# Second attention: the rotary step of a unit in two GpSimd instructions where there were four

## The chip, the cores and the metric

The kernel runs on one core of a Trainium2 chip. The metric is the device time of one execution in microseconds; lower is better. The engines of the core are TensorE (PE), VectorE (DVE), ScalarE (ACT), GpSimd (POOL) and SyncE (SP), which issues the transfers.

## The reference

The computation is a decoder of two layers over 4 sequences of 256 rows with 256 features. Each layer is an attention, a cross attention and a feed-forward part with experts, each followed by a residual sum and a normalisation. The change concerns the attention of the second layer. It has 16 heads of 128 features; the first 64 features of each head of the queries, of the local keys and of the compressed keys are rotated by position after they are normalised:

```python
def rmsnorm(x, w):
    return x * jax.lax.rsqrt(jnp.mean(x * x, axis=-1, keepdims=True) + EPS) * w

def apply_rope(x, pos):
    half = ROPE_DIM // 2
    ...
    cos, sin = (jnp.cos(ang), jnp.sin(ang))
    x1, x2, rest = (x[..., :half], x[..., half:ROPE_DIM], x[..., ROPE_DIM:])
    return jnp.concatenate([x1 * cos - x2 * sin, x1 * sin + x2 * cos, rest], axis=-1)
...
q = apply_rope(rmsnorm(q, qn_w), pos)
ck = apply_rope(rmsnorm(entries @ Wk + bk, kn_w), block_ends)
lk = apply_rope(rmsnorm((hidden_states @ Wlk + blk).reshape(Bq, Sq, NH, D).transpose(0, 2, 1, 3), kn_w), pos)
```

The scores of a query go to the 64 compressed keys (a softmax over the best 8) and to the local keys of its window of 128; both results are averaged.

## The kernel before

Each engine has one instruction stream, written by hand. The function `attn1` holds the second attention. Its work is cut into slots: `NTASK` = 24 slots for each of the 4 sequences, and a few to drain at the end. In a slot the loops of the five engines each run their part of several overlapping steps, in a fixed order; semaphores join them.

A unit is the projection of 128 rows to 4 heads (512 values a row). For each sequence there are 24 units: 8 of queries, 8 of local keys, 8 of values; the 16 of queries and keys are normalised and rotated. A unit of this kind passes through these steps:

- PE projects (L1907, `project`); DVE adds the bias on its way out of PSUM (L2210, `bias_in`; L2204 is the same for values).
- ACT squares (L2081), DVE sums the squares of each head (L2217) and forms the mean (L2219, `norm_in`), GpSimd raises to the power -1/2 (L2407, `unit_at`), DVE multiplies (L2226, `unit_normed`). The unit then lies in `qs`, one of three buffers.
- GpSimd rotates it (L1885 to L1889, `rotate`, called by `rotated_at` through `rotate_unit`). The tables `rope_q` and `rope_k` hold cosines and sines times the weights of the normalisation, folded once by DVE. Two buffers `rot` take the products.
- PE turns the four heads (L1932, `turn`), and ACT copies them to `qT` or `kT`.

Beside this, the heads of earlier units go through the scores (L2000 to L2002), maxima on DVE (L2273 to L2285), exponentials on ACT (L2137 to L2142), and a normalisation on DVE (L2292 to L2296). The softmax over the best 8 entries goes back and forth between GpSimd (L2442 `sparse_in`, L2447 `sparse_mid`, L2453 `sparse_out`), ACT (L2165) and DVE (L2301 to L2305 `sparse_sums`). The compressed keys of a sequence take a short rotation of their own, with one row of 64 in place of four (`entries_rotated`). In a slot, GpSimd's order is: rotation of the unit of the slot before, `sparse_mid`, the power of this slot's unit, `sparse_in`, `sparse_out`.

GpSimd executes in order. In `rotate`, a drain stands between the three multiplications and the addition that reads them. The steps of the first four units of the first sequence, and those of the first cross attention's inputs of the next part, already overlap the end of the stage ahead; both kernels have this alike.

## Time and profile before

| what | us |
|---|---|
| three runs, median | 1668.01 (1662.62 to 1670.38) |
| the profiled execution | 1668.67 |
| its span | 1666.6 |
| the second attention's loop within it | about 896 to 1392 |

The profile is of one execution. Busy time of an engine is the sum of the durations of its instructions; a chain of waits follows the last instruction back, at each step to whatever released it. Durations of single instructions come from the rows of a line or a stretch.

### The profile page before, as it was taken

What the parts mean: (1) busy time and instruction counts of PE and PEld (TensorE: products, weight loads), DVE (VectorE), ACT (ScalarE), POOL (GpSimd) and SP (SyncE); (2) the same over time, 40 slices, a digit from 0 to 9 for tenths busy, and PEclk for the clock granted to TensorE, in tenths of its full rate; (3) what the DMA queues carried; (4) which work ended last, traced back from release to release, by engine and by line L of the source; (5) the groups of instructions that cost most, each with busy time, mean ns of one, the idle gap of its engine ahead of it and who ended that gap; (6) DMA issues with size and microseconds to landing.
All of it is one profiled execution on the core that took longest, in us unless ns stands there. A gap on an engine that the chain in (4) does not pass through costs nothing. (4 is left out here: it accounts for less than half of the span.)

```text
span 1666.6 us, 23640 instructions
## 1 busy us (share of the span) xinstructions
PE 1531.9 (92%) x7335; PEld 1111.4 (67%) x7370; DVE 1063.0 (64%) x2782; ACT 772.2 (46%) x1900; POOL 781.7 (47%) x903
## 2 busy tenths in 40 slices
PE   7989789999999999999997889889899998999998
PEld 6888567787777777547464556556656667855646
DVE  4798567777787776633344777767767865743331
ACT  3556467777777777310122434434444444411110
POOL 4997346656566555201024657647746752210101
PEclk9999999999999999999999999999999999989999
DMA  8534852322332231510022000000000024000000
GB/s 301 185 159 178 331 227 102 127 105 73 133 123 100 102 127 45 229 57 1 1 90 64 1 1 1 1 1 1 1 1 1 1 106 149 1 1 1 13 1 13
DMA packets 38204, 131.35 MB, mean 79 GB/s; under 512 B 6240, under 2 KB 22880, under 8 KB 25664
## 3 DMA queue, kind: packets, MB, share of 16 engines
q1 hardware_dynamic: 38080, 129.85, 20.9%
q8 instruction: 60, 0.98, 0.2%
q14 instruction: 64, 0.52, 0.1%
HBM read 107.81 MB, written 22.02 MB: 78 GB/s over the span
## 5 line engine op out<-in xcount | busy, mean ns | idle before, releaser
L1907 PE MATMUL ps<-big,x_and_work 128*128 128x512 f32 x384 | 191.0, 622 | 0.0
L128 POOL TENSOR_TENSOR x_and_work<-x_and_work 128x512 f32<-128x512 f32 (+1 forms) x22 | 23.9, 1086 | 304.6 <-DVE x_and_work L120 304.0
L912 ACT ACTIVATE x_and_work<-ps 128x512 f32<-128x512 f32 (+1 forms) x68 | 40.6, 597 | 236.2 <-PE ps L802 236.2
L1711 POOL TENSOR_TENSOR x_and_work<-x_and_work 128x512 f32<-128x512 bf16 x64 | 74.2, 1159 | 142.2 <-DVE x_and_work L1754 142.2
L2407 POOL TENSOR_TENSOR big<-big,consts 128x4 f32<-128x4 f32 x64 | 65.7, 1027 | 150.4 <-DVE big L2219 146.5
L1028 DVE TENSOR_TENSOR x_and_work<-ps,x_and_work 128x512 f32<-128x512 f32 (+1 forms) x66 | 45.6, 691 | 139.4 <-PE ps L808 138.6
L1932 PE MATMUL ps<-consts,x_and_work 128*128 128x128 f32 x528 | 86.3, 286 | 50.5 <-POOL x_and_work L1889 26.3
L802 PE MATMUL ps<-x_and_work,side 128*128 128x512 f32 (+1 forms) x272 | 130.2, 601 | 0.0
L808 PE MATMUL ps<-x_and_work,side 128*128 128x512 f32 (+1 forms) x272 | 128.9, 596 | 0.0
L837 PE MATMUL ps<-big,x_and_work 128*128 128x256 f32 (+1 forms) x544 | 125.4, 384 | 0.0
L1326 PE MATMUL ps<-ring,xq 128*128 128x512 f32 x384 | 115.9, 432 | 5.2 <-ACT x_and_work L1468 5.2
L1932 PEld LDWEIGHTS ps<-consts,x_and_work 128*128 128x128 f32 x528 | 61.0, 144 | 88.3 <-POOL x_and_work L1889 43.7
L837 PEld LDWEIGHTS ps<-big,x_and_work 128*128 128x128 f32 (+1 forms) x544 | 100.5, 190 | 22.3 <-issue 10.3
L1907 PEld LDWEIGHTS ps<-big,x_and_work 128*128 128x128 f32 x384 | 74.3, 201 | 60.7 <-issue 51.1
L1691 POOL TENSOR_TENSOR x_and_work<-x_and_work,consts 128x4 f32<-128x4 f32 x88 | 89.2, 1018 | 36.7 <-DVE x_and_work L1575 32.2
L808 PEld LDWEIGHTS ps<-x_and_work,side 128*128 128x128 f32 (+1 forms) x272 | 51.4, 189 | 67.1 <-issue 67.1
L2137 ACT ACTIVATE x_and_work<-ps,big 128x128 f32<-128x128 f32 x64 | 23.3, 364 | 145.1 <-DVE big L2285 81.5
L1326 PEld LDWEIGHTS ps<-ring,xq 128*128 128x128 f32 x384 | 71.8, 194 | 25.1 <-ACT x_and_work L1468 10.7
L802 PEld LDWEIGHTS ps<-x_and_work,side 128*128 128x128 f32 (+1 forms) x272 | 50.2, 189 | 53.4 <-issue 51.3
L1583 DVE TENSOR_TENSOR x_and_work<-ps,x_and_work 128x512 f32<-128x512 f32 x88 | 60.5, 688 | 38.9 <-POOL x_and_work L1691 38.6
L1413 PE MATMUL ps<-wproj,cq 128*128 128x256 f32 x512 | 78.3, 295 | 2.1 <-POOL cq L1717 2.1
L1717 POOL TENSOR_TENSOR cq<-x_and_work 128x512 fp32r<-128x512 f32 x64 | 74.4, 1163 | 9.9 <-issue 7.8
(347 smaller groups left out, 4087.6 us busy)
## 6 DMA issues: line engine op xcount, KB each, us to landing
ring<-blocks SPq DMA_DIRECT2D x48, 1024.0 KB, 4.8
blocks<-ring SPq DMA_DIRECT2D x20, 1024.0 KB, 3.9
wproj<-blocks SPq DMA_DIRECT2D x8, 1024.0 KB, 19.2
side<-in_f_wg SPq DMA_DIRECT2D x2, 2112.0 KB, 11.2
side<-in_f_wu SPq DMA_DIRECT2D x2, 2112.0 KB, 14.7
big<-in_b_wproj SPq DMA_DIRECT2D x1, 4096.0 KB, 29.0
big<-in_f_wd SPq DMA_DIRECT2D x2, 2048.0 KB, 16.5
big<-in_b_wq SPq DMA_DIRECT2D x1, 2048.0 KB, 13.2
```

The source lines that it names most:

```text
L802: last = nc.tensor.matmul(ps[0:m, c % 2, :], wg[:, k, c * P:c * P + m], xT[:, k, :], start=k == 0, stop=k == HC - 1)
L808: last = nc.tensor.matmul(ps[0:m, 2 + c % 2, :], wu[:, k, c * P:c * P + m], xT[:, k, :], start=k == 0, stop=k == HC - 1)
L837: last = nc.tensor.matmul(ps[:, bank, (t - first) * H:(t - first + 1) * H], hT[c][0:m, t * P:(t + 1) * P], wd[0:m, c, :], start=c == 0, st ...
L1326: last = nc.tensor.matmul(bank, xq[:, j, k * S + t * P:k * S + (t + 1) * P], block[:, place % RING, part, k, :], start=k == part == 0, sto ...
L1413: last = nc.tensor.matmul(ps[:, 6, t * H:(t + 1) * H], cq[:, pair % 2, i, t * P:(t + 1) * P], wproj[:, c // 4, part, c % 4, :], start=Fals ...
L1583: nc.vector.tensor_tensor(qn[:, i % 2, :].rearrange("p (h d) -> p h d", h=HG), ps[:, BANK[n % 3], :].rearrange("p (h d) -> p h d", h=HG), ...
L1691: nc.gpsimd.tensor_tensor(rr[:, i % 2, :], ss[:, i % 2, :], g.minus_half[0:P, 0:HG], ALU.pow).then_inc(rr_ready, 1)
L1711: nc.gpsimd.tensor_tensor(sp[:, pair % 2, :], ybf[:, pair % 2, :], mbf[:, pair % 2, :], ALU.add)
L1717: nc.gpsimd.tensor_tensor(cq[:, pair % 2].rearrange("p a s -> p (a s)"), sp[:, pair % 2, :], mbf[:, pair % 2, :], ALU.subtract).then_inc(c ...
L1907: last = nc.tensor.matmul(ps[:, PJ_BANK[u % 2], :], xT[b % 2][:, c, t * P:(t + 1) * P], wt[:, c, cols], start=c == 0, stop=c == HC - 1)
L1932: last = nc.tensor.transpose(ps[:, BANK[n % 2], a * P:(a + 1) * P], tile, ident)
L2407: nc.gpsimd.tensor_tensor(rr[:, i % 2, :], ss[:, i % 2, :], g.minus_half[:, 0:HG], ALU.pow).then_inc(rr_ready, 1)
```

## The change

In `rotate`, `rows` is a unit as 4 heads of 128, of which the first 64 are used; `tables` are 128 values a row; `room` is the buffer of products. Before, one instruction multiplies the 64 features of each head by the cosines (256 elements), two instructions multiply the second half by minus the sines and the first half by the sines (128 elements each, written in exchanged places), and after a drain a fourth adds both products. Now one instruction multiplies the 64 features twice, with the cosines and with the sines (512 elements; the input is read twice through a repeated outer dimension). After the drain, the addition reads the second product with its two halves exchanged, by a step of -32 elements. For that the table holds the sines in the order sin, -sin, and the weights folded into it are no longer exchanged.

```diff
     def rotate(eng, rows, tables, room, heads):
-        a, c = (room[:, i, 0:heads * 64].rearrange("p (h d) -> p h d", h=heads) for i in range(2))
-
-        def table(lo, hi):
-            return tables[:, lo:hi].unsqueeze(1).to_broadcast([P, heads, hi - lo])
-
-        eng.tensor_tensor(a, rows[:, :, 0:64], table(0, 64), ALU.mult)
-        eng.tensor_tensor(c[:, :, 0:32], rows[:, :, 32:64], table(64, 96), ALU.mult)
-        eng.tensor_tensor(c[:, :, 32:64], rows[:, :, 0:32], table(96, 128), ALU.mult)
+
+        both = room[:, :, 0:heads * 64].rearrange("p i (h d) -> p i h d", h=heads)
+        eng.tensor_tensor(both, rows[:, :, 0:64].unsqueeze(1).to_broadcast([P, 2, heads, 64]),
+                          tables.rearrange("p (i d) -> p i d", i=2).unsqueeze(2).to_broadcast([P, 2, heads, 64]),
+                          ALU.mult)
         eng.drain()
-        return eng.tensor_tensor(rows[:, :, 0:64], a, c, ALU.add)
+        a, c = (both[:, i].rearrange("p h (k d) -> p h k d", k=2) for i in range(2))
+        return eng.tensor_tensor(rows[:, :, 0:64].rearrange("p h (k d) -> p h k d", k=2), a, c[:, :, ::-1, :],
+                                 ALU.add)
...
-    z["rope"] = np.concatenate([cos, cos, -sin, sin], 1).astype(np.float32).reshape(3, P, P).transpose(1, 0, 2)
+    z["rope"] = np.concatenate([cos, cos, sin, -sin], 1).astype(np.float32).reshape(3, P, P).transpose(1, 0, 2)
...
-        gains.append(np.concatenate([a[:64], a[32:64], a[:32]]))
+        gains.append(np.concatenate([a[:64], a[:64]]))
```

GpSimd's stream in the loop, two units in a row, before (`x_and_work` holds the units and the products, `side` the tables, `big` the means and factors):

```order
L2407 TENSOR_TENSOR big<-big,consts 128x4
L1885 TENSOR_TENSOR x_and_work<-x_and_work,side 128x256
L1886 TENSOR_TENSOR x_and_work<-x_and_work,side 128x4x32
L1887 TENSOR_TENSOR x_and_work<-x_and_work,side 128x4x32
L1889 TENSOR_TENSOR x_and_work<-x_and_work 128x4x64
L2407 TENSOR_TENSOR big<-big,consts 128x4
L2453 TENSOR_TENSOR x_and_work<-x_and_work,big 128x256
L1885 TENSOR_TENSOR x_and_work<-x_and_work,side 128x256
L1886 TENSOR_TENSOR x_and_work<-x_and_work,side 128x4x32
```

Another piece of the same loop on GpSimd in the changed kernel, also two units (below the edit, a line number is one less than before):

```order
L1882 TENSOR_TENSOR x_and_work<-x_and_work,side 128x512
L1887 TENSOR_TENSOR x_and_work<-x_and_work 128x4x64
L2446 TENSOR_TENSOR x_and_work<-x_and_work 128x256
L2406 TENSOR_TENSOR big<-big,consts 128x4
L1882 TENSOR_TENSOR x_and_work<-x_and_work,side 128x512
L1887 TENSOR_TENSOR x_and_work<-x_and_work 128x4x64
L2452 TENSOR_TENSOR x_and_work<-x_and_work,big 128x256
```

The three multiplications have become one (L1882); nothing else changes its place.

The short rotation of the compressed entries, GpSimd before:

```order
L2407 TENSOR_TENSOR big<-big,consts 128x4
L1885 TENSOR_TENSOR x_and_work<-big,side 128x64
L1886 TENSOR_TENSOR x_and_work<-big,side 128x32
L1887 TENSOR_TENSOR x_and_work<-big,side 128x32
L1889 TENSOR_TENSOR big<-x_and_work 128x64
L1885 TENSOR_TENSOR x_and_work<-x_and_work,side 128x256
```

And now:

```order
L2406 TENSOR_TENSOR big<-big,consts 128x4
L1882 TENSOR_TENSOR x_and_work<-big,side 128x128
L1887 TENSOR_TENSOR big<-x_and_work 128x64
L1882 TENSOR_TENSOR x_and_work<-x_and_work,side 128x512
L1887 TENSOR_TENSOR x_and_work<-x_and_work 128x4x64
```

Here too four instructions have become two, in the same place.

## Rows read from the trace of the kernel before

**Rows 1.** The page: span, and each engine's busy us (share) xinstructions.

```profile
span 1666.6 us, 23640 instructions
...
PE 1531.9 (92%) x7335; PEld 1111.4 (67%) x7370; DVE 1063.0 (64%) x2782; ACT 772.2 (46%) x1900; POOL 781.7 (47%) x903
```

**Rows 2.** Loop of the attention: stretch, length, busy us PE PEld DVE ACT POOL, clock.

```profile
896.00:1392.00 496.00, 441.60 (x1841) 297.38 (x1870) 362.03 (x1247) 219.26 (x626) 302.51 (x458) 0.97 0.08 27
```

**Rows 3.** Waits from 1063.69 to 1190.51 us: us in total, times, longest.

```profile
PE ps L1932 <- POOL x_and_work L1889: 7.6, 5, 2.4
```

**Rows 4.** GpSimd's groups by form, rotation only: count | busy us, mean ns.

```profile
L1885 POOL TENSOR_TENSOR x_and_work<-x_and_work,side 128x256 f32<-128x256 f32 x64 | 46.7, 729 | 65.4 <-DVE x_and_work L2226 65.4
...
L1886 POOL TENSOR_TENSOR x_and_work<-x_and_work,side 128x128 f32<-128x128 f32 x64 | 29.2, 456 | 0.0
...
L1889 POOL TENSOR_TENSOR big<-x_and_work 128x64 f32<-128x64 f32 x4 | 1.3, 320 | 0.6
L1885 POOL TENSOR_TENSOR x_and_work<-big,side 128x64 f32<-128x64 f32 x4 | 1.3, 319 | 0.0
...
L1886 POOL TENSOR_TENSOR x_and_work<-big,side 128x32 f32<-128x32 f32 x4 | 1.0, 252 | 0.0
```

**Rows 5.** Three lines of GpSimd with 512 elements: ns min/median/max.

```profile
L2464 POOL TENSOR_TENSOR x_and_work<-x_and_work,side x4: 1269/1483/1697, 1004.2 to 1365.1; 128x512 f32<-128x512 f32 x4
...
L2924 POOL TENSOR_TENSOR x_and_work<-x_and_work,big x4: 1264/1268/1274, 1406.5 to 1461.4; 128x512 f32<-128x512 f32 x4
...
L131 POOL TENSOR_TENSOR x_and_work<-x_and_work,big x4: 1041/1042/1043, 1060.3 to 1405.5; 128x512 f32<-128x512 f32 x4
```

**Rows 6.** GpSimd in order of time, one rotation: start us, us.

```profile
1077.19 0.73 POOL L1885 TENSOR_TENSOR x_and_work<-x_and_work,side 128x256 f32<-128x256 f32 x1 [1.96 <-DVE x_and_work L2226]
1077.88 0.45 POOL L1886 TENSOR_TENSOR x_and_work<-x_and_work,side 128x128 f32<-128x128 f32 x1
1078.29 0.45 POOL L1887 TENSOR_TENSOR x_and_work<-x_and_work,side 128x128 f32<-128x128 f32 x1
1078.88 0.72 POOL L1889 TENSOR_TENSOR x_and_work<-x_and_work 128x256 f32<-128x256 f32 x1
```

**Rows 7.** VectorE in order of time, the same stretch.

```profile
1078.11 0.24 DVE L2303 TENSOR_SCALAR big<-big 128x4 f32<-128x4 f32 x1
...
1079.11 0.52 DVE L2292 TENSOR_SCALAR big<-big 128x2 f32<-128x2 f32 x1
```

**Rows 8.** Pieces of the chain of waits: start us, us, engine, line (POOLq: the sequencer).

```profile
907.50 0.48 DVE big L2219
...
921.15 0.76 POOLq L1888
...
952.07 0.56 DVE big L2292
...
998.61 0.26 POOLq L1888
...
1301.57 0.58 DVE big L2292
...
1349.47 0.48 DVE big L2219
...
1358.76 0.77 POOLq L1888
```

**Rows 9.** TensorE: two stretches with granted clock, then two waits in order of time.

```profile
920.00:924.00 4.00, 3.53 (x9) 0.57 0.00 0
...
1241.00:1244.50 3.50, 3.44 (x9) 0.53 0.00 0
...
1098.18 0.65 PE L1932 MATMUL ps<-consts,x_and_work 128*128 128x128 f32 x4 [1.65 <-POOL x_and_work L1889]
1114.13 2.19 PE L1932 MATMUL ps<-consts,x_and_work 128*128 128x128 f32 x9 [1.95 <-POOL x_and_work L1889]
```

**Rows 10.** VectorE, the line of the mean of squares: ns min/median/max.

```profile
L2219 DVE TENSOR_SCALAR big<-big x64: 169/170/476, 856.5 to 1355.6; 128x4 f32<-128x4 f32 x64
```

## The prediction, made before the changed kernel had run

> **What bounds the kernel now.** I read the page first, then the stretch in which the edited lines run, then the chain of waits there. The profiled execution took 1668.67 us; its span is 1666.6 us, in which TensorE is busy for 92% and GpSimd for 47% [rows 1]. By these totals GpSimd bounds nothing. The rotation, however, runs only in the second attention. Its main loop lies between about 896 and 1392 us, and there TensorE is busy for 441.6 of 496 us, VectorE for 362.0 and GpSimd for 302.5 [rows 2]. No engine is full, so the stage is held by hand-overs between engines. The waits of one turn of it (1063.7 to 1190.5 us, the second of the four batch entries) show TensorE idle for 7.6 us in five waits that the rotation's last instruction ends [rows 3]; what waits is the transpose of the rotated unit. The chain of waits tells what of the rotation sets the end: it passes through the rotation of a 256-element unit 17 times, the first at 921 us and the last at 1359 us, and three times through the short rotation of the compressed entries [rows 8].
>
> **What a rotation costs before and after.** Before: L1885, L1886, L1887, a drain and L1889. A typical one starts at 1077.19 us and its last instruction, 0.72 us long, starts at 1078.88 us, so 2.41 us in all; 0.14 us lie between the end of L1887 (1078.74 us) and the start of the add [rows 6]. After: one multiplication of 512 elements, the same drain, one add of 256 elements. The add keeps its 0.72 us, if its reversed second operand costs nothing.
>
> The 512-element multiplication is not in this trace. Its price follows from the four multiplications that are: 64 elements take 319 ns, 256 take 729 ns, 128 take 456 ns and 32 take 252 ns [rows 4]. From 64 to 256 that is 410 ns for 192 elements, 2.14 ns each; one row of 64 and four rows of 64 lie on the same line as one and four rows of 32, so rows as such cost nothing. 729 + 256 x 2.14 gives 1277 ns. The nearest row of the same size is L2924, 512 floats plus a second operand that is repeated over an outer dimension: 1264 to 1274 ns [rows 5]. I take 1.27 us. The lower bound is L131 with 1.041 us, where the second operand is one value per inner row; the upper bound is L2464, which has the same form as L2924 and took 1.483 us in the median and 1.697 us at most [rows 5]. The new rotation is then 1.27 + 0.14 + 0.72 = 2.13 us, 0.28 us less. The short one goes from 319 + 2 x 252 + 320 ns plus the gap to 456 + 320 ns plus the gap [rows 4]; since instructions overlap by some 0.04 us, it saves about 0.21 us.
>
> **Where the 0.28 us reach the end.** First, the rotations on the chain: 17 x 0.28 + 3 x 0.21 = 5.4 us.
>
> Second, VectorE. Small VectorE instructions are stretched when they meet a GpSimd instruction. L2219, the mean of squares of the next unit, takes 170 ns in the median and up to 476 ns [rows 10]; L2292 takes 0.52 us at 1079.11 us, ending at 1079.63 us, just after L1889 ended at 1079.60 us [rows 6, 7]. So they are held until the add is over. On the chain there are 22 such L2219, the first at 907.50 us and the last at 1349.47 us, 13 of them with about 0.30 us over the free duration and nine with 0.14 to 0.23 us; and five such L2292 of 0.52 to 0.58 us, the first at 952.07 us and the last at 1301.57 us [rows 8]. Free, L2292 takes no longer than L2219, since it is the same operation on two values in place of four. The add ends 0.28 us earlier, so each gives back the smaller of its excess and 0.28 us: 13 x 0.28 + 1.8 + 5 x 0.28 = 6.8 us. Past that L2219 is itself ready, and the path through ScalarE's squares is next late; an even shorter rotation would gain little there.
>
> Third, what the longer instruction takes back. At present VectorE can slip in where L1885 ends and L1886 ends. L2303, a step of the second softmax of a pair of heads, begins at 1078.11 us and is over at 1078.35 us, just after L1886 ends at 1078.33 us [rows 6, 7]. With one multiplication from 1077.19 to 1078.46 us it would end at about 1078.48 us, 0.13 us later. It runs 32 times, once for each pair of heads. I count each of the 17 that the chain holds as delayed so: 17 x 0.13 = 2.2 us go back.
>
> The Trainium skill, page "SBUF — State Buffer", section "SBUF: two separate sides", says that VectorE and GpSimd share one pair of ports, which whichever instruction started first keeps to its end, while the other blocks entirely. The ends of L2292 and L1889, 0.03 us apart, agree with it. The rule speaks against this change, since a VectorE instruction that comes just after the start of the new multiplication is held for 1.27 us and not for 0.73 us; if every L2303 on the chain came that early, the sum would lose 17 x 0.54 = 9 us in place of 2.2 us.
>
> Fourth, TensorE's clock. In seven stretches of the loop the granted clock is at its lower level, 1.2 GHz of 2.4; in the first of them it averages 0.57 over 4 us, in the last 0.53 over 3.5 us, so each loses about 1.7 us of full speed [rows 9]. They follow long waits for the rotation: the wait of 1.95 us at 1114 us is followed by one, a wait of 1.65 us at 1098 us is not [rows 9]. Three of the seven follow waits of 1.95 or 1.96 us, which 0.28 us would bring to about 1.67 us. I count half of these three: 1.5 x 1.7 = 2.5 us. This is the least certain term.
>
> Sum: 5.4 + 6.8 - 2.2 + 2.5 = 12.5 us off 1668.67 us gives 1656.2 us. The median of the three runs is 1668.01 us, 0.7 us below the profiled one, so I say **1655.5 us**. The new tables come from the same DMAs with the same bytes, and the three foldings of them on VectorE keep their size: no cost. The instruction stream of the other engines is unchanged. That 136 of GpSimd's 903 instructions go [rows 1] is no gain by itself, only through the terms above.
>
> **Rivals.** *The clock gives more or nothing.* If all seven slow stretches go, the fourth term is 11.9 us and the time 1646 us; if none goes, 1658 us. For it: six of the seven follow a wait for the transpose of a rotated unit, of which [rows 9] shows one. Against: two of them follow waits above 2.3 us, which remain above 2 us.
>
> *Part of the gain is eaten, no measurable change.* Either the multiplication with its third dimension or the add with its reversed rows costs more than the line says. With the multiplication at 1.34 us the rotation saves 0.21 us: the first two terms fall to 8.9 us, the third grows to 3.4 us, and the clock gives nothing: 1668.0 - 5.5 = 1662.5 us. For it: no row here shows a GpSimd operand with three dimensions or a negative step. Against: rows of 32 and of 64 lie on one line.
>
> *Slower.* The same mechanism from the point at which it decides. Let x be the surcharge of a rotation over 2.13 us. The first two terms lose 47x (20 passes of the chain and 27 held instructions), the third another 17x. 12.2 - 47x = 2.2 + 17x gives x = 0.16 us: a multiplication above 1.43 us, or one of 1.27 us with an add above 0.88 us, makes the kernel slower. At L2464's longest, 1.70 us, x is 0.43 us: 12.2 - 20.2 - 9.5 = -17.5, which gives 1685.5 us. For it: L2464's median of 1.48 us lies above that point. Against: L2924, without other work, takes 1.27 us.
>
> That the rotation isn't shortened at all is no case of its own: two instructions are gone for certain, and only their successor's price is open.
>
> **How the numbers follow.** Forecast (1651 to 1659) 0.46; more from the clock or a cheaper multiplication (below 1651) 0.16; partly eaten (1660 to 1676) 0.29; slower 0.09. About 0.5%, 8.3 us, is what a measurement of this kernel can tell from no change, so faster means below 1659.7 us and slower above 1676.3 us: 0.62, 0.29 and 0.09. The range reaches from the case in which all seven stretches go, 1646 us, to the eaten case just past its break-even, 1671 us (x = 0.2 us); what is left out is the slower rival and some of the lower tail.
>
> **What would show it.** The multiplication at 1.27 us and the add at 0.72 us, with 2.13 us from the start of one to the end of the other; L2219's median unchanged and its longest near 0.25 us; L2303 longer by some 0.13 us; the turns of the loop down from 126.8 us (1063.7 to 1190.5 us) to about 123.5 us; fewer than seven stretches at the lower clock. A multiplication above 1.4 us, an add above 0.85 us, or L2303, L2294 and L2296 held for more than they gave back would make the forecast wrong.

## The result, and the profile after

| | before | after |
|---|---|---|
| median of ten runs, us | 1668.34 (1662.62 to 1672.27) | 1659.24 (1656.74 to 1664.50) |
| profiled execution, its span, us | 1668.67, 1666.6 | 1662.32, 1660.5 |

The medians differ by 9.1 us. The ratio after to before, which carries the interval, is 0.9967, 95% interval 0.9953 to 0.9981: some 5.5 us, where 12.5 were forecast. Faster, but by less than half of it, and within the 8.3 us that count as no change.

The page of the changed kernel, its span, busy times and the shares of the chain, against [rows 1]:

```profile
span 1660.5 us, 23504 instructions
...
PE 1526.0 (92%) x7335; PEld 1113.0 (67%) x7370; DVE 1068.1 (64%) x2782; ACT 771.2 (46%) x1900; POOL 760.5 (46%) x767
...
issue 15%; DVE 13%; PE 6%; POOL 5%; ACT 3%; DVEq 3%; POOLq 1%; ACTq 0%
```

The chain's shares in the kernel before:

```profile
issue 17%; DVE 9%; POOL 7%; PE 6%; ACT 3%; DVEq 2%; POOLq 2%; ACTq 0%
```

GpSimd lost 21 us of work, and its share of the chain fell from 7 to 5%; VectorE's rose from 9 to 13%. The lines of the changed kernel (ns min/median/max, first and last start), against [rows 4, 10]. Below L1889 a line's number is one less than before:

```profile
L1882 POOL TENSOR_TENSOR x_and_work<-x_and_work,side x64: 1263/1270/1284, 861.7 to 1356.2; 128x512 f32<-128x512 f32 x64
L1887 POOL TENSOR_TENSOR x_and_work<-x_and_work x64: 721/726/735, 863.1 to 1357.6; 128x256 f32<-128x256 f32 x64
L2216 DVE TENSOR_REDUCE big<-x_and_work x64: 653/685/689, 858.9 to 1352.2; 128x4 f32<-128x512 f32 x64
L2218 DVE TENSOR_SCALAR big<-big x64: 169/170/894, 859.7 to 1353.0; 128x4 f32<-128x4 f32 x64
L2302 DVE TENSOR_SCALAR big<-big x32: 170/374/1219, 924.0 to 1387.4; 128x4 f32<-128x4 f32 x32
L2304 DVE RECIPROCAL big<-big x32: 177/178/178, 924.4 to 1387.7; 128x4 f32<-128x4 f32 x32
```

The same line as L2302 in the kernel before:

```profile
L2303 DVE TENSOR_SCALAR big<-big x32: 170/244/683, 922.1 to 1390.2; 128x4 f32<-128x4 f32 x32
```

The prices came out as forecast: 1.27 us and 0.73 us, a rotation of 2.14 us. VectorE's side did not: L2302 is longer by 0.13 us in the median, as forecast, but up to 1.22 us, and the mean L2218 goes up to 0.89 us where 0.25 was forecast ([rows 10] has 0.48).

What TensorE's transposes wait for in the turn from 1061.40 to 1187.50 us, against [rows 3] (us in total, times, longest):

```profile
PE ps L1931 <- POOL x_and_work L1887: 5.7, 4, 2.0
...
PE ps L1931 <- DVE x_and_work L2295: 4.3, 6, 1.4
```

The second of these in the same turn of the kernel before:

```profile
PE ps L1932 <- DVE x_and_work L2296: 1.8, 4, 0.6
```

The wait for the rotation fell by 1.9 us; the wait for VectorE's normalisation of the next head rose by 2.5 us.

For what follows I use two measures from the order of time. The *loop* runs from the start of the first rotation to the end of the last row normalisation (L131): 858.50 to 1406.49 us before, 861.70 to 1402.05 after. Its *net* length leaves out what TensorE lost at the lower clock level, half of each such stretch (mostly 1.7 us a stretch; it comes and goes). This is an estimate, and takes out too much where a step would have waited for another engine anyway. A *step* is the time from the end of one rotation to the end of the next, also net; there are 63. When a kernel was run again (in_sum and the changed kernel, below), its steps from the tenth on agreed within 0.02 us, but for one of the changed kernel that was 0.28 us longer; so steps tell what medians can't. The first steps agree less, so that the net loop of a repeat differs by 0.8 to 1.2 us. Loop and net loop went from 547.99 and 530.92 us to 540.35 and 524.99: 5.9 us net. The clock's loss in the whole span is 33.0 us before and 32.5 after.

### The profile page after: what moved, and what is told of

Read it like the earlier page. It is cut to its first block and busy times, and to the rows that moved or that the text cites. A ratio compares the mean times of both kernels' runs of the same rounds, so it can differ in the third digit from the quotient of the medians.

```text
span 1660.5 us, 23504 instructions
## 1 busy us (share of the span) xinstructions
PE 1526.0 (92%) x7335; PEld 1113.0 (67%) x7370; DVE 1068.1 (64%) x2782; ACT 771.2 (46%) x1900; POOL 760.5 (46%) x767
## 5 line engine op out<-in xcount | busy, mean ns | idle before, releaser
L1882 POOL TENSOR_TENSOR x_and_work<-x_and_work,side 128x512 f32<-128x512 f32 x64 | 81.3, 1271 | 67.7 <-DVE x_and_work L2225 67.7
## 6 DMA issues: line engine op xcount, KB each, us to landing
side<-in_f_wg SPq DMA_DIRECT2D x2, 2112.0 KB, 11.5
big<-in_b_wq SPq DMA_DIRECT2D x1, 2048.0 KB, 12.5
```

The lines of the kernel that those rows point to most:

```text
L1882: eng.tensor_tensor(both, rows[:, :, 0:64].unsqueeze(1).to_broadcast([P, 2, heads, 64]), tables.rearrange("p (i d) -> p i d", i=2).unsquee ...
```

## The experiments

All medians stand beside runs of the kernel before on the same chip.

| run | median, us (before there) | ratio, 95% | loop, us | net, us |
|---|---|---|---|---|
| before | | | 547.99 | 530.92 |
| after | 1659.24 (1668.34) | 0.9967, 0.9953 to 0.9981 | 540.35 | 524.99 |
| again | 1659.50 (1665.20) | 0.9988, 0.9968 to 1.0008 | 541.14 | 525.78 |
| split | 1666.68 (1665.20) | 1.0005, 0.9987 to 1.0022 | 543.92 | 530.27 |
| drains | 1669.76 (1665.20) | 1.0026, 1.0007 to 1.0044 | 548.88 | 530.11 |
| long | 1670.94 (1665.20) | 1.0048, 1.0029 to 1.0067 | 552.39 | 537.03 |
| no_mult | 1645.89 (1668.09) | 0.9869, 0.9852 to 0.9886 | 528.21 | 516.26 |
| in_sum | 1640.21 (1668.09) | 0.9835, 0.9817 to 0.9852 | 520.65 | 515.53 |
| in_sum_before | 1650.72 (1668.09) | 0.9906, 0.9889 to 0.9923 | 534.31 | 524.07 |
| between | 1660.56 (1668.09) | 0.9954, 0.9938 to 0.9970 | 538.90 | 520.13 |
| between_before | 1668.50 (1665.80) | 1.0020, 1.0007 to 1.0034 | 546.41 | 531.05 |
| three_of_four | 1659.37 (1665.80) | 0.9965, 0.9953 to 0.9977 | 541.67 | 528.02 |
| spread | 1658.33 (1665.15) | 0.9958, 0.9937 to 0.9978 | 539.64 | 525.99 |
| spread_idle | 1660.06 (1667.10) | 0.9961, 0.9947 to 0.9975 | 538.43 | 528.19 |
| spread_act | 1655.37 (1665.46) | 0.9948, 0.9929 to 0.9966 | 539.34 | 523.98 |

### The rotation's length

Two theories stood first. A: the multiplication of 1.27 us, and the instruction behind the add, hold small VectorE instructions that used to slip in. B: only the rotation's length counts, at one price per us.

*again* is the changed kernel once more; *no_mult* leaves out the rotary products, so that it computes something else and measures time only; *split* multiplies in two instructions of 256; *drains* has five drains for one; *long* adds a multiplication of 128 elements into spare room.

> The changed kernel once more, beside the kernel before on the same chip and beside the three runs that follow. Both theories: ratio 0.995 to 0.998, the multiplication at 1.27 us, the add at 0.73 us. Theory A (holds): VectorE's small instructions (the mean of squares L2218, the sparse sums L2302) lose time to the longer multiplication or to the instruction behind the add, once or twice in each turn of the loop, at the same places as in the first profile: at least three L2302 above 1.1 us and at least four L2218 above 0.7 us. Theory B (length only): the end follows the length of the rotation at a fixed rate, some 20 us per us of rotation, whatever is held; the held ones may move from run to run.

> The 512-element multiplication as two of 256, cosines then sines; table, drain and reversed add as in the changed kernel. The rotation takes 0.69 + 0.73 + 0.14 + 0.72 = 2.28 us, 0.13 us less than before and 0.15 us more than with one multiplication, and no instruction of it is longer than 0.73 us. Theory A: what the shorter rotation loses comes back because L2302 and L2218 are held for 0.73 us at most; the time is within 2 us of the changed kernel (ratio to before 0.996 to 0.998), and no L2302 is above 0.9 us. Theory B: half of the gain is gone, 2.5 to 3 us off the kernel before, ratio 0.998 to 0.9985.

```diff
-        eng.tensor_tensor(both, rows[:, :, 0:64].unsqueeze(1).to_broadcast([P, 2, heads, 64]),
-                          tables.rearrange("p (i d) -> p i d", i=2).unsqueeze(2).to_broadcast([P, 2, heads, 64]),
-                          ALU.mult)
+        for i in range(2):
+            eng.tensor_tensor(both[:, i], rows[:, :, 0:64],
+                              tables[:, i * 64:(i + 1) * 64].unsqueeze(1).to_broadcast([P, heads, 64]), ALU.mult)
```

> The changed kernel with five drains in place of one between the multiplication and the add: the rotation grows by four drains of unknown length, estimated between 0.03 and 0.14 us each from the gap of 0.14 us that the one drain leaves, so to between 2.25 and 2.7 us, while nothing holds the port in the added time. Theory B: ratio to before 1 + 20 us x (length - 2.41 us) / 1668 us, so between 0.998 and 1.0035. Theory A: above that by 2 to 5 us at every length, since the holds by the 1.27 us multiplication stay and the rotation's gain is gone.

```diff
-        eng.drain()
+        for _ in range(5):
+            eng.drain()
```

> The changed kernel with one more multiplication of 128 elements in each rotation of a unit, into a spare room that nobody reads: the rotation takes 2.13 + 0.41 = 2.54 us, 0.13 us more than before. Theory B: 2.6 us slower than before, ratio 1.0015. Theory A: the L2218 that wait for the end of the add are held 0.13 us longer than before, 22 of them on the chain, and the longer multiplication's own holds come on top: 6 to 10 us slower than before, ratio 1.0035 to 1.006.

```diff
...
+        if heads > 1:
+            eng.tensor_tensor(spare, rows[:, :, 0:32],
+                              tables[:, 64:96].unsqueeze(1).to_broadcast([P, heads, 32]), ALU.mult)
```

> The changed kernel without the multiplication and its drain (the rotary products are left out, so only the add of 0.72 us is a rotation): 1.41 us shorter than 2.13 us. If the rotation's length still passes to the end as the prediction's first two terms took it, 20 rotations x 1.41 us = 28 us and more under the changed kernel. Theory C: from the bias L2225 to the power L2406 VectorE and ScalarE need 3.1 us by themselves, of 3.2 us now, so these slots give 0.1 us each and the others little: 2 to 8 us under the changed kernel.

```diff
-        eng.tensor_tensor(both, rows[:, :, 0:64].unsqueeze(1).to_broadcast([P, 2, heads, 64]),
-                          tables.rearrange("p (i d) -> p i d", i=2).unsqueeze(2).to_broadcast([P, 2, heads, 64]),
-                          ALU.mult)
-        eng.drain()
```

*again* has the held instructions at the places of the first profile, three L2302 above 1.1 us and five L2218 above 0.7 us. Its ratio, 0.9988, missed the 0.995 to 0.998 expected and can't be told from no change, nor from the 0.9967 of the first runs.

By the rotation's length the net loop is 516.3 us at 0.73 us (no_mult), 525.0 at 2.14, 530.1 at 2.39 (drains) and 537.0 at 2.54 (long): 6 us per us of rotation below the changed kernel, 20 just above it, 46 beyond. Theory B, one slope of 20, falls with *long* alone (the ratio 1.0048 is 8 us, not 2.6). Theory A is right on *long*. On *drains* the ratio is in its range (1.0026), but the net loop is that of the kernel before within the spread (530.1 and 530.9 us), so the holds do not show there. Theory A is wrong on *split*: there L2302 begins 0.2 us after the second of the two multiplications and is held to its end (0.52 us), the power still comes 0.3 us behind the add, and the whole gain is gone (net 530.3 us). The flat side says where the gain stops. The power behind the rotation, in the loop, of the changed kernel and of no_mult (count | busy, mean ns | idle before it, by whom):

```profile
L2406 POOL TENSOR_TENSOR big<-big,consts 128x4 f32<-128x4 f32 x60 | 61.6, 1027 | 80.5 <-DVE big L2218 78.6
```

```profile
L2402 POOL TENSOR_TENSOR big<-big,consts 128x4 f32<-128x4 f32 x60 | 61.7, 1028 | 132.6 <-DVE big L2214 132.4
```

60 rotations shorter by 1.41 us are 85 us; 54 of them became GpSimd's wait for VectorE's mean. no_mult's gain against the changed kernel, 16 us by the two ratios and 8.7 net, is above the 2 to 8 expected, and far below the 28 of the prediction's slope.

### The mean behind the held instruction

In a slot with a pair's L2302, VectorE does the pair's sums first and then the row sum L2216 and the mean L2218, for which GpSimd's power waits. One such slot of the changed kernel, GpSimd and VectorE in order of time (start us, us):

```profile
1028.72 1.27 POOL L1882 TENSOR_TENSOR x_and_work<-x_and_work,side 128x512 f32<-128x512 f32 x1 [2.03 <-DVE x_and_work L2225]
1030.14 0.73 POOL L1887 TENSOR_TENSOR x_and_work<-x_and_work 128x256 f32<-128x256 f32 x1
1031.17 1.01 POOL L2406 TENSOR_TENSOR big<-big,consts 128x4 f32<-128x4 f32 x1 [0.31 <-DVE big L2218]
...
1029.64 0.38 DVE L2302 TENSOR_SCALAR big<-big 128x4 f32<-128x4 f32 x1
1030.09 0.18 DVE L2304 RECIPROCAL big<-big 128x4 f32<-128x4 f32 x1
1030.19 0.66 DVE L2216 TENSOR_REDUCE big<-x_and_work 128x4 f32<-128x512 f32 x1
1030.92 0.17 DVE L2218 TENSOR_SCALAR big<-big 128x4 f32<-128x4 f32 x1
```

The same slot of the kernel before:

```profile
1032.01 0.72 POOL L1889 TENSOR_TENSOR x_and_work<-x_and_work 128x256 f32<-128x256 f32 x1
1032.84 1.02 POOL L2407 TENSOR_TENSOR big<-big,consts 128x4 f32<-128x4 f32 x1
...
1032.38 0.38 DVE L2219 TENSOR_SCALAR big<-big 128x4 f32<-128x4 f32 x1
```

Before, the mean L2219 was ready early, was held until the add was over, and the power followed the add at 0.11 us. After, L2302 ends 0.03 us behind the multiplication (1030.02 to 1029.99), so the mean comes only after the add, unheld, and the power 0.30 us behind the add. Four kernels test this (theory C: this path is late now; D: the gain went elsewhere): the mean's instruction taken out (*in_sum*), in the kernel before too (*in_sum_before*), and the row sum and mean moved ahead of L2302 in both (*between*, *between_before*).

> The changed kernel without VectorE's small instruction for the mean (L2218): ScalarE's square scales by 128^-0.5 and a 129th column holds the epsilon, so the row sum itself is the mean plus epsilon. Theory C (the new late path): in the 16 slots in which a pair's L2302 is held by the multiplication, L2216 and L2218 start late and GpSimd's power L2406 begins 0.3 us after the add, not 0.1 us; and at some four places L2218 is held by a GpSimd instruction that follows the add. Without L2218 that is 16 x 0.2 = 3.2 us and some 4 x 0.5 = 2 us: 4 to 6 us under the changed kernel, about 10 us under before. Theory D (the gain went elsewhere: into TensorE's transposes that wait for the normalised probabilities, or the rotation is not on the path): within 1.5 us of the changed kernel.

```diff
...
-            nc.scalar.activation(sq[:, i % 2, :], qs[:, u % 3, :], ACT.Square).then_inc(sq_ready, 1)
+            nc.scalar.activation(sq[:, i % 2, :, 0:P], qs[:, u % 3, :].rearrange("p (h d) -> p h d", h=HG), ACT.Square,
+                                 scale=P ** -0.5).then_inc(sq_ready, 1)
...
-            after(nc.vector.tensor_reduce(ss[:, i % 2, :], sq[:, i % 2, :].rearrange("p (h d) -> p h d", h=HG), AX_X, ALU.add))
-            nc.vector.tensor_scalar(ss[:, i % 2, :], ss[:, i % 2, :], 1.0 / P, EPS_RMS, ALU.mult, ALU.add).then_inc(ms_ready, 1)
+            nc.vector.tensor_reduce(ss[:, i % 2, :], sq[:, i % 2], AX_X, ALU.add).then_inc(ms_ready, 1)
...
+            nc.vector.memset(sq[:, :, :, P:P + 1], EPS_RMS)
```

> The same edit in the kernel before (L2219 gone). Theory C: there the power L2407 begins 0.1 us after the add in these slots, so L2219, though held until the add ends, is not what it waits for: 0 to 2 us under the kernel before, clearly less than the edit gives in the changed kernel. Theory D: the same difference as in the changed kernel, whatever it is.

> The changed kernel with another order on VectorE and the same instructions: L2300, then the row sum L2216 and the mean L2218, then L2302 and L2304 of the pair. So nothing stands between L2216 and its squares when L2302 is held by the multiplication. Theory C: the power follows the add at 0.1 us in these 16 slots, 3.2 us less; against it the normalisation L2291 to L2295 of the next head comes 0.4 us later, which costs at some places: 1 to 4 us under the changed kernel. Theory D: not faster than the changed kernel, 0 to 2 us slower.

```diff
-            after(nc.vector.tensor_reduce(srs[:, m % 2, :], spx[:, m % 2, :].rearrange(
-                "p (a c) -> p a c", c=NC), AX_X, ALU.add))
+            nc.vector.tensor_reduce(srs[:, m % 2, :], spx[:, m % 2, :].rearrange(
+                "p (a c) -> p a c", c=NC), AX_X, ALU.add)
+            if behind is not None:
+                norm_in(*behind)
+            else:
+                nc.vector.drain()
             after(nc.vector.tensor_scalar(srs[:, m % 2, :], srs[:, m % 2, :], 1e-9, 2.0,
                                           ALU.max, ALU.mult))
...
```

> The kernel before with the row sum and the mean (L2217, L2219) put between the pair's L2301 and L2303, which in the changed kernel took 4.9 us off the second attention with the clock's loss taken out. Theory C: before the change the mean waits for the add anyway and the power follows the add at 0.1 us, so there is nothing to take here: within 2 us of the kernel before in that measure. If it gives the same 4 to 5 us here (theory D: the order is simply better and has nothing to do with the rotation), the long multiplication's hold is not what ate the gain.

*between* took 4.9 us net from the changed kernel and nothing (+0.1) from the kernel before: the order is worth something only beside the longer multiplication. That is theory C's mark. The steps that end with the second unit of a group of four show it directly: most took about 4.68 us in the changed kernel and 4.51 in *between*, 4.76 us before and 4.79 in *between_before*. The median of *between* did not follow (0.9954 against 0.9967), because the loop lost more to the lower clock level, 18.8 us where the changed kernel lost 15.4. The same slot in *between*, the power (now L2410) at 0.10 us behind the add:

```profile
1029.42 0.73 POOL L1887 TENSOR_TENSOR x_and_work<-x_and_work 128x256 f32<-128x256 f32 x1
1030.25 1.02 POOL L2410 TENSOR_TENSOR big<-big,consts 128x4 f32<-128x4 f32 x1
...
1029.98 0.20 DVE L2218 TENSOR_SCALAR big<-big 128x4 f32<-128x4 f32 x1
```

Without the mean, the change brings 8.5 us net (524.07 to 515.53) in place of 5.9, and 13.7 us of loop with the clock. The sizes expected of *in_sum* and *in_sum_before* were far too small, though: 9.5 us net against the changed kernel for 4 to 6, and 6.9 us in the kernel before for 0 to 2. There, too, the mean had a price that theory C overlooked: without it the power begins 0.05 us ahead of the add's end (1026.13 to 1026.18 us), in place of 0.11 us behind it.

*three_of_four* gives the old rotation back to the first unit of each group of four.

> The changed kernel with the old rotation in four instructions for the first unit of each group of four, in whose slot a pair's L2302 runs; the other three units of a group have the new one. A quarter of the shortening is given up. If each shortened rotation is worth the same (theory D), a quarter of the gain is lost: 1 to 2 us above the changed kernel. Theory C (in these slots the long multiplication holds L2302, which delays L2216 and L2218 and so the next power by 0.2 us, and at the turn's end by more): the slot after returns its full 0.28 us in 16 groups in place of 0.08, which is 3.2 us; the three turn ends that now lose 0.48 us and the third group that loses 0.2 us lose nothing, 2 us; some 13 slots lose their 0.15 us, 2 us. In sum about 3 us under the changed kernel though a quarter of the edit is undone (2 us above to 4 us below in the median, since single stretches of the clock of 1.7 us come and go; in the profile, from rotation end to rotation end with the clock's loss taken out, 2 to 4 us less than the changed kernel).

The step behind these slots did gain its whole 0.28 us (0.08 in the changed kernel). Still the net loop is 3.0 us above the changed kernel's, not 3 us below: the first unit's own step lost 0.29 us against the changed kernel, at the turns' ends too. So the multiplication of those slots is not what delays the turn's end.

### The turn's end

The last slot of a turn in the changed kernel, GpSimd, VectorE and TensorE:

```profile
1170.59 1.28 POOL L1882 TENSOR_TENSOR x_and_work<-x_and_work,side 128x512 f32<-128x512 f32 x1 [1.96 <-DVE x_and_work L2225]
1172.00 0.72 POOL L1887 TENSOR_TENSOR x_and_work<-x_and_work 128x256 f32<-128x256 f32 x1
1172.68 0.61 POOL L2452 TENSOR_TENSOR x_and_work<-x_and_work,big 128x256 f32<-128x256 f32 x1
...
1172.06 1.33 DVE L2311 COPY big<-big 64x128 f32<-64x128 f32 x2
...
1174.84 0.76 PE L1931 MATMUL ps<-consts,x_and_work 128*128 128x128 f32 x5 [1.40 <-DVE x_and_work L2295]
```

The same in the kernel before:

```profile
1175.43 0.76 POOL L1889 TENSOR_TENSOR x_and_work<-x_and_work 128x256 f32<-128x256 f32 x1
...
1175.07 0.54 DVE L2312 COPY big<-big 64x128 f32<-64x128 f32 x2
...
1177.53 0.76 PE L1932 MATMUL ps<-consts,x_and_work 128*128 128x128 f32 x5 [0.63 <-DVE x_and_work L2296]
```

L2311 copies the compressed values (`spread_entries`). Before, the copies began 0.36 us ahead of the add and were over in 0.54 us. After, L2302 makes them 0.13 us later (1.47 us after the rotation's start in place of 1.34) and the add comes 0.28 us earlier, so they begin 0.06 us behind it and are held through it and through the next GpSimd instruction, L2452. The normalisation and TensorE's transposes follow 0.77 us later. Three kernels move the copies: behind the normalisation (*spread*), one slot later into a wait of VectorE (*spread_idle*), and onto ScalarE (*spread_act*).

> The changed kernel with the two copies of spread_entries (L2311), for the second batch entry and later, placed behind the normalisation of the next slot on VectorE in place of ahead of it. In the changed kernel they begin 0.06 us after the add has begun, are held through the add and the GpSimd instruction behind it (1.33 us in place of 0.54 before) and push the normalisation L2291 to L2295 back, for which TensorE's transposes then wait 1.40 us in place of 0.63. Theory E (this hold is the loss at the turn's end): the two steps in question go from +0.48 and +0.44 us against the kernel before to about -0.15, and the three turn ends together take 1.5 to 2.5 us off the second attention against the changed kernel (clock's loss taken out). Rival F (another VectorE instruction is caught in its place, or the transposes are late anyway): within 0.7 us of the changed kernel in that measure. The medians can hardly tell: 1657 against 1659 us.

```diff
                 normalise(bh, head_of(h))
+            if b and n == 5:
+                spread_entries(b)
...
-            if b is not None and n == (4 if b else 0):
+            if b == 0 and n == 0:
                 spread_entries(b)
```

> As spread, but the two copies stand one slot later still, between the bias L2209 and the row sum L2216, where VectorE waits 1.07 us for ScalarE's squares and GpSimd has nothing to run (idle from 4.0 to 8.8 us after the rotation). In spread TensorE's wait went back to 0.64 us, but the copies took the 0.77 us from VectorE's own next steps (L2203 again began 2.1 us after the rotation, in before 1.2), and the step to the first rotation stayed at 14.79 us. Theory G (the turn's end is late on both paths because VectorE lost 0.77 us to the held copies): here both paths are free of it, the steps at the two turn ends in question fall from 14.80 us to about 14.0 us, and the three turn ends take 1.5 to 2.5 us off the second attention against the changed kernel, the clock's loss taken out. Rival F: 14.8 us still, within 0.7 us of the changed kernel.

```diff
                 bias_in(bu, u)
+            if b and n == 6:
+                spread_entries(b)
...
```

> As spread_idle, but the two copies run on ScalarE (for the second batch entry and later), between its two turnings L2100, where it sits idle from 0.73 us before the rotation's end to 0.75 us after it. spread_idle freed VectorE as meant (the row normalisation's power began 8.08 us after the rotation, as before the change, in place of 8.85), but TensorE's first values waited for the late copies until 6.46 us in place of 4.74. Theory G: neither path is late here, so the steps at the two turn ends (14.80 us now, 14.32 before) fall to about 14.0 us, and the three turn ends take 1.5 to 2.5 us off the second attention against the changed kernel, the clock's loss taken out. Rival F (something else is late there): within 0.7 us of the changed kernel.

```diff
+            if b and n == 4:
+                act.wait_ge(o_ps, b * NPAIR)
+                act.wait_ge(cv_in, b + 1)
+                for i in range(2):
+                    rows = slice(64 * i, 64 * i + 64)
+                    last = nc.scalar.activation(cvp[rows, i, :], cvn[rows, :], ACT.Copy)
+                last.then_inc(cv_ready, 1)
...
```

*spread* refuted theory E: TensorE's wait went from 1.40 back to 0.64 us, yet the step stayed at 14.79 us (14.80), which is put down here to the copies' 0.86 us on VectorE's own path (1170.81 us). *spread_idle* freed VectorE there, but its step stayed at 14.77 us too: TensorE's first values now wait for the copies, which end 0.10 us before them (TensorE, where the profile names no releaser, then VectorE):

```profile
1176.59 0.67 PE L2015 MATMUL ps<-x_and_work,big 128*128 128x256 f32 x2 [1.55 <-issue]
```

```profile
1176.04 0.45 DVE L2311 COPY big<-big 64x128 f32<-64x128 f32 x2
```

*spread_act* harms neither. There the copies run in ScalarE's gap, and the transposes wait 0.64 us:

```profile
1170.75 0.63 ACT L2183 ACTIVATE big<-big 64x128 f32<-64x128 f32 x2
```

```profile
1172.97 0.77 PE L1931 MATMUL ps<-consts,x_and_work 128*128 128x128 f32 x5 [0.64 <-DVE x_and_work L2302]
```

The steps at the ends of the first two turns fall by 0.77 us each, from 14.80 to 14.03 us at the second (14.33 before the change: now all of the 0.28 us arrives). At the third the transposes wait 0.63 in place of 1.40 us too, but there the changed kernel's step (16.05 us) holds a stretch at the lower clock and *spread_act*'s (14.54 us) none, so the gain can't be read; both lie above the 14.31 us before. So the held copies are the loss at the second turn's end; at the first they were held before the change too (0.91 us at 1047.97 us), so moving them gains there what the change had not lost. The net loop shows 1.0 us, where 1.5 to 2.5 were expected, and that is no more than a repeat differs by; two steps of the third turn gave back 0.36 and 0.56 us, for reasons not followed here. By the ratios *spread_act* can't be told from the changed kernel.

### A version that beats both

> The changed kernel without the mean's instruction, as in in_sum, and with the row sum ahead of the pair's three instructions on VectorE. In in_sum the power begins 0.07 us after the add in the 16 slots of a pair and -0.05 us in the others; theory C: 16 x 0.12 = 1.9 us less than in_sum. Against it the normalisation of the next head comes later by up to 0.8 us, which may cost as much: 3 us below to 3 us above in_sum, so 25 to 31 us under the kernel before.

> in_sum once more, beside in_sum_first on the same chip: 0.9835 of the kernel before within 0.002.

> The same move in the changed kernel without the mean's instruction (in_sum): its turn ends lose in the same way (copies of 1.33 us). Theory E: 1.5 to 2.5 us below in_sum, about 0.982 to 0.985 of the kernel before. Rival F: the same as in_sum.

> The same in the changed kernel without the mean's instruction, the fastest so far. Theory G: 1.5 to 2.5 us under in_sum in the second attention with the clock's loss taken out, about 1636 us and 0.982 to 0.984 of the kernel before. Rival F: as in_sum.

> The same in the changed kernel without the mean's instruction. Theory G: 1.5 to 2.5 us under in_sum in the second attention, the clock's loss taken out, 1635 to 1639 us. Rival F: as in_sum.

| run | median, us (before there) | ratio, 95% | net, us |
|---|---|---|---|
| in_sum_first | 1642.88 (1665.80) | 0.9865, 0.9841 to 0.9889 | 516.48 |
| in_sum_again | 1639.40 (1665.80) | 0.9856, 0.9827 to 0.9885 | 514.35 |
| in_sum_spread | 1637.92 (1665.15) | 0.9846, 0.9817 to 0.9875 | 514.56 |
| in_sum_spread_idle | 1644.15 (1667.10) | 0.9874, 0.9849 to 0.9898 | 513.23 |
| in_sum_spread_act | 1647.48 (1665.46) | 0.9896, 0.9878 to 0.9914 | 515.70 |

in_sum and in_sum_spread can't be told apart: 1638 to 1640 us, some 1.5% under the kernel before and over 1% under the changed one by the ratios. The row sum first (in_sum_first) gained nothing, as its expectation allowed. The moved copies were expected to bring 1.5 to 2.5 us net here; in_sum_spread differs from in_sum only in early steps that differ in in_sum_again as well, so it brought nothing, and in_sum_spread_idle has the shortest net loop but no shorter time. In in_sum_spread_act the turn ends gained 0.6 to 0.9 us each, but 0.3 to 0.8 us came back in other steps, two stretches of the lower clock in its later turns where in_sum has none, and the median is 7 us worse; why its other runs are slower still than its profiled one stays open.

## Why the prediction missed, point by point

**Prices: right.** 1.270 and 0.726 us, 2.14 us together, no surcharge for the third dimension or the reversed rows. The rivals that needed a dearer instruction are out.

**The first two terms, 12.2 us: the rotation ends earlier as forecast, but only some steps return it.** The steps between the ninth and the last rotation, net, after less before, by the unit with whose rotation the step ends, the units counted in fours as they are rotated; beside them the change without the mean (in_sum less in_sum_before):

| step ends with | steps | with the mean, us | without it, us |
|---|---|---|---|
| first unit | 13 | -0.6 | +0.3 |
| second unit | 14 | -0.6 | -2.6 |
| third unit | 14 | -3.9 | -3.7 |
| fourth unit | 14 | +0.8 | -2.7 |
| the eight steps ahead | 8 | -1.5 | +0.3 |
| all | 63 | -5.8 | -8.4 |

Only the third unit's step returns 0.28 us each. The second's mostly returns 0.08: there the power waits for the mean that L2302 made late. The first's returns 0.15 in the plain case. There, before, the normalisation's L2292 (0.25 us at 1146.28 us) ran out with the multiplications, ahead of the add. After, L2302 makes it miss that gap, and it is held by the add (VectorE, then TensorE's transposes that wait for it):

```profile
1143.77 0.70 DVE L2291 TENSOR_SCALAR big<-big 128x2 f32<-128x2 f32 x1
```

```profile
1145.79 0.77 PE L1931 MATMUL ps<-consts,x_and_work 128*128 128x128 f32 x5 [0.64 <-DVE x_and_work L2295]
```

The second turn's end (+0.47) and the slots after the third group (up to +0.23) take back most of the first units' gain. The fourth's returns nothing, since there the power waits for the mean and the mean for ScalarE's squares; and at the third group of three turns it loses 0.3 us. That last is this place (GpSimd, VectorE, TensorE; [rows 9] has the wait before):

```profile
1104.69 0.73 POOL L1887 TENSOR_TENSOR x_and_work<-x_and_work 128x256 f32<-128x256 f32 x1
1105.37 0.73 POOL L2446 TENSOR_TENSOR x_and_work<-x_and_work 128x256 f32<-128x256 f32 x1
...
1109.18 1.27 POOL L1882 TENSOR_TENSOR x_and_work<-x_and_work,side 128x512 f32<-128x512 f32 x1 [1.96 <-DVE x_and_work L2225]
...
1105.41 0.72 DVE L2218 TENSOR_SCALAR big<-big 128x4 f32<-128x4 f32 x1
...
1111.36 0.66 PE L1931 MATMUL ps<-consts,x_and_work 128*128 128x128 f32 x4 [1.96 <-POOL x_and_work L1887]
```

Here the mean follows ScalarE's squares, not the rotation. Before, it began while the add ran and was over as the add ended. Now the add ends 0.28 us earlier, the mean misses that end and is held by the next instruction, L2446, to 1106.13 us; the next rotation waits 1.96 us for its unit. In in_sum, which has no mean to hold, TensorE waits 1.28 us there, and this step gains 0.32 us in place of losing 0.30.

The flaw of the working was to add up passes of one chain of before as though nothing lay just behind it. The text said "past that L2219 is itself ready, and the path through ScalarE's squares is next late", but set no price on it. Had each step of the first three units returned its 0.28 us, these 41 steps would have given 11.5 us, near the 12.2; the 55 steps of the table gave 4.3. So some 7.2 us came back, and that is the third term.

**The third term, 2.2 us: this is the step that failed, by its size.** The forecast gave each held L2303 on the chain 0.13 us and let it end there. The 0.13 us was right at L2302 itself; what it does to those behind was left out, and so was what the earlier add does to them. By the steps: 14 second units at 0.20 us, 2.8; 13 first units at 0.13, 1.7; two turn ends whose copies slip behind the add, 0.6 each, 1.3; three held means at 0.3, 0.9. That is 6.7 us in place of 2.2, of the 7.2 us in the table. The size of the third turn's end is an estimate, taken from the second, since TensorE waits 1.40 us for the normalisation there too (1300.33 us). *between* shows the first of these, *spread_act* the third, *in_sum* the fourth; the second is read from the traces only and was not tried by itself.

**The rule cited** held. The Trainium skill, page "SBUF — State Buffer", section "Who interferes with whom", also says that copies and tensor_scalar can take the shared ports and that tensor_reduce on this chip never contends. The traces agree: the tensor_scalars L2302 and L2218 range from 0.17 to 1.22 and 0.89 us, while the row sum L2216 stays at 0.65 to 0.69 us, also beside the add (1030.19 us above). *in_sum* folds an instruction of the first kind into one of the second. The case that the prediction priced, L2302 just behind the start of the multiplication, came three times: 1.15 to 1.22 us at 1059.3, 1185.5 and 1312.0 us, where the same three took 0.68 us before, so 0.54 us longer at most. The prediction used the rule only for one instruction being held longer (9 us for all 17), not for others being moved into a later hold.

**The fourth term, 2.5 us: this failed too, and gave nothing.** The three waits of 1.95 us that were to become 1.67 stayed at 1.95 to 1.96 (1111.36 us above; [rows 9]), since the unit itself came later, and a stretch at the lower level still follows each. Of the seven stretches one went (954 us) and one came (1301 us). The direction is right where the waits do shrink: in in_sum no wait above 1.5 us is left between 930 and 1350 us, and its two middle turns ran wholly at 2.4 GHz. The length of the wait alone does not settle it, though. In the changed kernel the two waits above 2.3 us fell to 1.77 and 1.86 us (1077.08 and 1203.34 us), and the stretches behind them stayed; one of 1.78 us in in_sum (1358.24 us) has none behind it. The two turns (stretch, length, busy PE PEld DVE ACT POOL, granted clock):

```profile
1052.80:1171.70 118.90, 109.31 (x483) 75.15 (x482) 91.01 (x303) 55.88 (x158) 74.68 (x87) 1.00 0.00 1
1171.70:1290.50 118.80, 109.33 (x483) 74.99 (x481) 90.83 (x304) 55.93 (x158) 74.47 (x87) 1.00 0.00 1
```

A turn there is 118.9 us; 126.2 us in the changed kernel, 126.8 before, and 123.5 forecast.

**Range and rivals.** 1659.24 us lies within 1646 to 1671, and only 3.7 us above the forecast. That nearness is in part luck: by the ratio less than half of the forecast gain is there. The rival "partly eaten" named the outcome, but by a dearer multiplication; what ate the gain was VectorE.

## What to carry to other kernels

A shorter GpSimd instruction moves the ends at which held VectorE instructions are let go, so list every small one that starts within the saved time of such an end, before and after, and follow what waits for each. An instruction that a trace shows held to the end of another may itself be nearly late, as the mean was here: the saving is bounded by its own inputs, and that bound is a number to work out, not a remark. Taking the held instruction off the path (a reduce in place of a tensor_scalar) brought more here, 0.9906 by itself, than shortening what holds it, 0.9967.

## What was not expected of the hardware

One tensor_scalar of 0.17 us and the drain ahead of it, 64 times, were worth some 16 us in the kernel before (ratio 0.9906): 6.9 us of the net loop, 6.8 us of the clock's loss in it, and the rest within the spread of runs. And cutting GpSimd's long multiplication in two took the whole gain away, though no piece was longer than 0.73 us and the rotation grew by only 0.14 us against the changed kernel's, to 2.28. The traces suggest that what counts is where the ends lie when VectorE's small instructions come, not only how long the pieces are; no run here parts the two.
